# The last write of q and k parts in two pieces, and one wait on the values per group of exponentials

## The edit

The last write of parts is issued as two transfers, part 0 of `DT` (the 128 features that hold quads 0 and 1) with a semaphore of its own, and the other three. The loads of rows of quad 0's second half and of quad 1 wait for the first of them; SyncE waits for the other after those loads, and GpSimd waits for both before it overwrites the buffer. In `exps` the wait on `pv_done` stays only for the first pair of a group.

```diff
+        quad0_out = sem("quad0_out")
...
                 sp.wait_ge(part1_done, 2 * j + 2)
-                sp.dma_start(qk_scr.rearrange("n c p r t -> r (n c p) t")[:, :, j * 2 * P:(j + 1) * 2 * P],
-                             parts[:, j % 2].bitcast(F32).rearrange("r n c p t -> r (n c p) t")
-                             ).then_inc(parts_out[j % 2], 16)
-            for j in range(2):
-                sp.wait_ge(parts_out[j], 16 * NT // 4)
+
+                last = j == NT // 2 - 1
+                for n, landed in ((slice(0, 1), quad0_out), (slice(1, DT), parts_out[j % 2])) if last else \
+                        ((slice(0, DT), parts_out[j % 2]),):
+                    sp.dma_start(qk_scr.rearrange("n c p r t -> r n (c p) t")[:, n, :, j * 2 * P:(j + 1) * 2 * P],
+                                 parts[:, j % 2, n].bitcast(F32).rearrange("r n c p t -> r n (c p) t")
+                                 ).then_inc(landed, 16)
...
+            sp.wait_ge(parts_out[0], 16 * NT // 4)
+            sp.wait_ge(quad0_out, 16)
             load_rows(0, slice(HALF, S))
             load_rows(1)
+            sp.wait_ge(parts_out[1], 16 * NT // 4)
             sp.wait_ge(v_clipped, NT)
...
             for j in range(2):
                 pool.wait_ge(parts_out[j], 16 * NT // 4)
+            pool.wait_ge(quad0_out, 16)
...
             def exps(g, u, i):
 
                 width, (taken, used, read, n) = columns(u), FILLS["score", g, u, i]
-                atleast(act, pv_done, g * NG + (u - 2))
+
+                if i == 0:
+                    atleast(act, pv_done, g * NG + (u - 2))
```

## The program it belongs to

```python
x = x + 0.5 * ffn(layernorm(x), W_gate, W_up, W_down)      # silu(x Wg) * (x Wu), then Wd; width 1376
x = x + attn(layernorm(x), ...)
x = x + 0.5 * ffn(layernorm(x), W_gate, W_up, W_down)

# attn:
qkv = jnp.clip(jnp.einsum('bsd,ed->bse', hidden_states, w_qkv), -8, 8)
q, k, v = jnp.split(qkv, 3, axis=-1)
q, k = _layer_norm(q, q_ln_w, q_ln_b), _layer_norm(k, k_ln_w, k_ln_b)
scores = jnp.einsum('bhqd,bhkd->bhqk', q, k) * 16 ** -0.5  # per head
scores = jnp.where(causal, scores + slopes[h] * (key - query), -jnp.inf)
attn = jnp.einsum('bhqk,bkhd->bqhd', jax.nn.softmax(scores, axis=-1), v).reshape(B, S, D)
return jnp.einsum('bsd,ed->bse', attn, w_out)
```

## Where the time went without the edit

| what | us |
|---|---|
| median of 3 runs | 772.52 (771.27 to 774.41) |
| the profiled execution | 770.67 |
| its span | 768.9 |
| busy: TensorE / VectorE / ScalarE | 730.6 / 450.4 / 346.4 |
| mean granted clock of TensorE | 0.971 |

### One profiled run, no edit

How to read it: one execution, slowest core, us unless ns; L and a number is a source line. 1 busy time by engine, 2 the same in 40 slices (tenths; PEclk the granted TensorE clock), 3 DMA queues, 4 the chain that set the end, 5 groups by cost and what they waited for, 6 DMA issues and landing times.

```text
span 768.9 us, 12118 instructions
## 1 busy us (share of the span) xinstructions
PE 730.6 (95%) x4472; PEld 504.1 (66%) x4472; DVE 450.4 (59%) x627; ACT 346.4 (45%) x637; POOL 40.2 (5%) x73
## 2 busy tenths in 40 slices
PE   4999999999999968999999999997899999999998
PEld 3788887888888834444444444432488888888886
DVE  5744356544678658888788788730177433453343
ACT  3433324443156610277677677686424433332331
POOL 4100000000112120000000000000011000000000
PEclk9999999999999988599999999997899999999999
DMA  8222632232013574523523523010002232232241
GB/s 314 76 89 82 261 109 83 82 98 106 0 55 130 196 231 64 95 44 53 96 41 56 95 41 55 6 46 1 1 2 83 82 116 89 83 103 103 82 136 55
DMA packets 23868, 67.99 MB, mean 88 GB/s; under 512 B 2932, under 2 KB 12148, under 8 KB 23364
## 3 DMA queue, kind: packets, MB, share of 16 engines
q1 hardware_dynamic: 23824, 67.39, 30.4%
HBM read 56.63 MB, written 12.06 MB: 89 GB/s over the span
## 4 chain that ended last, share of the span: by engine, by line
PE 86%; DVE 7%; ACT 3%; DMA 2%; issue 1%; SPq 1%; ACTq 0%; DVEq 0%
PE ring_ps L555 20%; PE ring_ps L557 19%; PE ring_ps L556 19%; PE ring_ps L757 10%; PE ring_ps L732 6%; DVE maxp L1150 5%; PE ring_ps L692 5%; PE ring_ps L741 2%; PE ring_ps L699 2%; ACT probs L935 1%; PE ring_ps L714 1%; PE ring_ps L663 1%; DMA qk_scr<-parts 1%; DMA raw<-w_ffn 1%; PE ring_ps L566 1%
## 5 line engine op out<-in xcount | busy, mean ns | idle before, releaser
L935 ACT ACTIVATE probs<-ring_ps 128x512 f32<-128x512 f32 (+2 forms) x320 | 155.6, 561 | 117.6 <-PE ring_ps L741 99.5
L1150 DVE TENSOR_REDUCE maxp<-ring_ps 128x2 f32<-128x1024 f32 (+5 forms) x163 | 172.8, 1096 | 37.1 <-PE ring_ps L699 18.6
L555 PE MATMUL ring_ps<-xnT_hi,gu_hi 128*128 128x512 f32 x352 | 140.5, 399 | 2.7 <-DVE xnT_lo L987 2.3
L557 PE MATMUL ring_ps<-xnT_hi,gu_lo 128*128 128x512 f32 x352 | 140.0, 398 | 0.0
L556 PE MATMUL ring_ps<-xnT_lo,gu_hi 128*128 128x512 f32 x352 | 139.9, 397 | 0.0
L757 PE MATMUL ring_ps<-probs,v_aug 128*32 128x512 f32 (+3 forms) x768 | 86.2, 521 | 3.3 <-ACT oT L915 2.6
L1028 DVE TENSOR_TENSOR hid<-ring_ps,silu 128x512 f32<-128x512 f32 x44 | 30.4, 691 | 100.5 <-PE ring_ps L557 95.0
L856 ACT ACTIVATE hid_hi<-hid 128x512 fp32r<-128x512 f32 x44 | 27.8, 632 | 129.2 <-DVE hid L1028 129.2
L692 PE MATMUL ring_ps<-rows 52*128 52x512 f32 (+3 forms) x384 | 74.3, 426 | 12.1 <-DMA rows<-bias_scr 6.3
L732 PE MATMUL ring_ps<-rows 54*128 54x512 f32 (+3 forms) x384 | 75.8, 429 | 5.7 <-ACT probs L935 3.6
L555 PEld LDWEIGHTS ring_ps<-xnT_hi,gu_hi 128*128 128x128 f32 x352 | 66.8, 190 | 19.8 <-DVE xnT_lo L987 2.7
(11 more groups left out here) (83 smaller groups left out, 811.0 us busy)
## 6 DMA issues: line engine op xcount, KB each, us to landing
raw<-w_ffn SPq DMA_DIRECT2D x44, 768.0 KB, 4.4
qk_scr<-parts SPq DMA_DIRECT2D x4, 2048.0 KB, 7.3
rows<-qk_scr SPq DMA_DIRECT2D x28, 256.0 KB
rows<-qk_scr SPq DMA_DIRECT2D x36, 128.0 KB
raw_qkv<-w_qkv SPq DMA_DIRECT2D x1, 3072.0 KB, 11.1
x_tok<-x SPq DMA_DIRECT2D x8, 256.0 KB, 5.1
y<-x_tok SPq DMA_DIRECT2D x8, 256.0 KB, 3.6
xn<-w_out SPq DMA_DIRECT2D x1, 1024.0 KB, 4.7
```

The source lines that it names most:

```text
L555: pe.matmul(dst, a_hi, b_hi, start=start, stop=False)
L557: return pe.matmul(dst, a_lo, b_hi, start=False, stop=stop)
L935: act.activation(dst, src, ACT.Exp).then_inc(probs_done, 1)
L1150: ins = dve.reduce_max(dst, src, AX_X)
```

## A guess before measuring

TensorE was taken to bound the kernel nearly everywhere, but SyncE's queue where the loads wait. Terms 2.9 + 0.7 + 0.1 = 3.7 us off 772.5 gave 768.8 us, in 766.2 to 771.8 us.

## Timing with the edit

Run time went down by 0.69%.

Over 20 executions of each kernel the changed one took 767.08 us (median), the one before 773.91 us; the ratio is 0.9931, 95% interval 0.9906 to 0.9956, so it is faster by 5.3 us (3.4 to 7.3) of 773; the two medians by themselves are 6.8 us apart, the two means 5.8 us. Single executions of one and the same kernel lie far apart: 767.1 to 777.8 us before, 762.9 to 772.1 us after. The profiled execution of the changed kernel took 767.04 us, 3.6 us less than that of before.

A forecast was written before the change was run, and what follows sets the result against it.

The forecast's parts named there:

- The loads start earlier: Loads of quad 0's second half start about 3.1 us earlier; rows arrive 2.9 us earlier, TensorE waits 3.4 us, not 6.35.
- The quarter of the write: In SyncE's queue, the first 512 KB of the 2048 KB last write was estimated to take 4.0 us to land.
- the sharing: Row loads share the queue with the write's other three quarters: 0.2 us taken off, issue of twelve loads unchanged at 6.2 us.
- The half clock behind the gap: After TensorE's idle stretch the low clock costs only about 1.5 us; a shorter gap may save half, 0.7 us.
- The dropped waits: Dropping a wait from 64 second exponentials brings 0.1 us at most, as the values' wait had been met already.
- Everything behind moves up whole: Behind the stretch after the gap everything is in order and moves up whole; no size of its own.

## Review

### Why the prediction was right, and where a step was wrong

The forecast was 768.8 us from 772.5, that is 3.7 us less, in 766.2 to 771.8 us. Measured were 5.3 us (3.4 to 7.3) and 767.08 us. Two things made the kernel faster, by nearly the same amount. The loads of quad 0's second half start behind a quarter of the last write instead of all of it, so TensorE waits 3.27 us for them instead of 6.35; that alone brought 2.7 to 2.9 us. And the dropped waits on the values brought 2.3 to 2.9 us. The forecast had the direction and the first of these right; its term for the second was far too small, and one step about the clock was wrong. In what follows the outputs' sixteen copies by ScalarE, two per quad, serve as landmarks, and the time at half clock is worked out from an execution's mean granted clock.

**The loads start earlier: right.** The forecast was that the rows of quad 0's second half arrive 2.9 us earlier, and TensorE waits 3.4 us instead of 6.35. In the traces they are used 12.78 us after the issue of the last write instead of 15.85, 3.07 us earlier, and TensorE waits 3.27 us. With only the split in place, the kernel was 2.9 us faster (ratio 0.9963, 0.9934 to 0.9992), and with the write still in two pieces but the loads waiting for both, TensorE's wait was back at 6.52 us. Inside the term two errors cancel. The quarter of the write took 3.2 us to land and not 4.0; and the loads, which share the queue with the other three quarters, took 7.10 us to issue instead of 6.16 (6.28 with the loads behind both pieces), where the forecast took issue as unchanged and put 0.2 us on the sharing. The Trainium skill, "DMA: Bandwidth & Descriptors", section "Anatomy of one DMA — SWDGE (gpsimd) path", gives for transfers issued from GpSimd about 2.0 us fixed, most of it for the confirmation that the last byte has landed, plus bytes / 436 GB/s; an estimate by it for 512 KB is 3.2 us and for 2048 KB 6.8 us. The traces agree within 0.3 us for these stores issued by SyncE, with 3.20 us and 7.10 us.

**The half clock behind the gap: wrong.** The forecast put its cost at 1.5 us, because VectorE paces the stretch from 291.60 us on, and gave half of it back, 0.7 us, for the shorter gap. When TensorE was kept busy through the gap with matmuls that nothing uses, the clock stayed at 1.00 there, the kernel before became 3.9 ± 0.9 us faster and the changed kernel 3.8 ± 0.9 us. So the low clock costs some two and a half times what was forecast, with a gap of 3.3 us as with one of 6.35 us. That the split gave part of it back can't be seen: the stretch from the first use of the rows to the first copy of the outputs took 45.04 and 45.09 us with the split, 44.8 us on the mean in the six traces with the late rows, and 41.3 us in the three with the gap filled. In the changed kernel's trace the half clock starts with the earlier arrival and lasts as late as before: 128x512 matmuls take 0.63 us from 284.9 to 292.6 us, where in the kernel before they did from 287.5 to 292.5 us, and from 280 to 295 us the granted clock is 0.66 in both. VectorE's pace doesn't hide it, because its reductions there wait for TensorE's products (1.07 us of idle time before the one at 289.00 us, 0.37 and 0.67 us before those at 291.73 and 293.62 us). The Trainium skill, "TensorE: Matmul & The Clock Gate", section "What's actually happening", says that the clock goes by how busy TensorE has recently been. By that rule filling the gap keeps the clock up, and the trace agrees (1.00 instead of 0.66 from 280 to 295 us).

**The dropped waits: the mis-sized term.** The forecast was 0.1 us at most, from TensorE's 5.1 us of waiting for exponentials. Three kernels without the waits of the first seven quads, and without the earlier loads, were 2.5 to 2.9 us faster than before (ratios 0.9963, 0.9967, 0.9963), by mean span 2.3 ± 0.5 us (767.86 ± 0.43 us against 770.14 ± 0.33). The traces show 0.38 us of it directly: from the first to the fourteenth copy of the outputs, seven quads, it was 189.19 us instead of 189.57, one delay of about 0.06 us a quad on the chain between ScalarE and TensorE. Most of the rest, about 1.5 us at 0.29 us for a microsecond of half clock, goes together with less half clock: 43.8 ± 0.9 us per execution without these waits, 48.9 ± 0.8 us with them. That is shown as a difference of means; why ScalarE's 0.06 us a quad should change how often the clock falls is not shown, and not in which stretch either. Dropping the last quad's eight waits alone brought no gain (ratio 1.0042, 1.0013 to 1.0071), and with the waits doubled the same seven quads still took 189.57 us. A wait list read for sums says what an engine lost in large pieces; a delay of 0.06 us inside TensorE's own pace is too small to be listed as a wait, and was only seen by measuring between two landmarks.

**The sum.** By mean span the split is 2.7 ± 0.9 us and the waits 2.3 ± 0.5 us, together 5.0; the whole change is 4.6 ± 0.6 us below the 77 executions of before, and 5.3 us by the ratio against its own 20. So the parts add up within their errors. That the forecast of 3.7 us came near this is in part luck: it had 2.9 us right, 0.7 us for a saving that didn't occur, and nearly nothing where 2.3 us were to be had.

**Everything behind moves up whole: right on the mean, wrong in a single trace.** With the gap filled in both kernels the split brought 3.7 ± 1.2 us, in line with the 3.07 us by which the rows come earlier. But in the two traces of before and after, of the 3.07 us only 1.3 us were left at the first copy of the outputs (57.87 us behind the issue of the write instead of 59.21), and 2.3 us came from the end of attention (30.72 us instead of 33.01), where hardly anything but the clock had changed; 0.4 us came from the steps between, and 0.47 us were lost by chance ahead of the write, which makes the 3.6 us between the two spans. The first loss and the gain at the end are within what the clock does from one trace to another: the stretch from the use of the rows to the first copy took 43.36 to 46.39 us in the six unfilled kernels with late rows, and the one at the end 27.43 to 36.99 us.

### What to carry to other kernels

When loads wait for a large store of which they need a part, send that part first and let the loads wait for it alone: here a quarter of 2 MB landed in 3.2 us instead of 7.1, and of the 4.0 us by which the loads started earlier 3.1 us were left, since they issued more slowly beside the rest of the store. When a gap leaves TensorE idle, count the half clock behind it as a cost of its own. Here it didn't measurably shrink when the gap went from 6.35 to 3.27 us, so shortening the gap and filling it were two different gains (3.1 and 3.8 us). And before a difference of a few microseconds between two traces is explained, compare their granted clocks, and measure between landmarks in a stretch where both are at full clock.

### What the runs showed of the hardware that wasn't expected

- The same stretch of 190 matmuls at the end of attention took from 27.43 to 36.99 us, by whether it was at half clock for 0 or for 27.4 us. The Trainium skill, "TensorE: Matmul & The Clock Gate", section "What's actually happening", says that the number of slow matmuls at a kernel's start differs from run to run of the same kernel. In the middle of this one it differs too: the 77 executions of the kernel before had a mean clock of 0.956 to 0.980.
- 25 matmuls that nothing uses, 6.08 us of TensorE's time, made the kernel 3.9 us faster.
- Loads issued by SyncE while its earlier store was still moving took 7.10 us from the first to the last of twelve issues; behind the whole store it was 6.16 us, and 6.28 us with the store in two pieces.
- A semaphore wait that was already met cost ScalarE nothing where an exponential follows another at once (189.57 us over seven quads with twice the waits), and 0.06 us where an exponential answers TensorE's products (it starts 0.38 us behind their start instead of 0.32), once a quad (189.57 us instead of 189.19).
